# The order of a head's eight query tiles in causal attention beside a projection

### What is the reference?

```python
def _L0_attn_ref(hidden_states, Wq, Wkv, Wo):       # (8, 2048, 4096)
    q = (hidden_states @ Wq).reshape(b, s, NUM_HEADS, HEAD_DIM)   # 32 heads of 128
    kv = hidden_states @ Wkv
    k, v = (kv[..., :HEAD_DIM], kv[..., HEAD_DIM:])
    scores = jnp.einsum('bqhd,bkd->bhqk', q, k) * scale
    bias = slopes[:, None, None] * (pos[None, None, :] - pos[None, :, None]).astype(jnp.float32)
    causal = pos[None, :] <= pos[:, None]
    scores = jnp.where(causal[None, None], scores + bias[None], -jnp.inf)
    attn = jax.nn.softmax(scores, axis=-1)
    out = jnp.einsum('bhqk,bkd->bqhd', attn, v).reshape(b, s, h)
    return out @ Wo

xn = _layernorm(x, axis=-1)
x = x + _L0_attn_ref(xn, ...) + _L0_ffn_ref(xn, ...)
```

### What was edited?

The eight tiles of a head are taken in the order 2, 8, 1, 7, 3, 6, 4, 5 (by place, the first tile is 1). In pass 0 the units of a head so have 2, 8, 1, 7, 3, 6, 4, 5 blocks of keys, in pass 1 they have 10, 16, 9, 15, 11, 14, 12, 13. The query slice, the bias window and the column of the context where a unit is put follow the tile. Neither the number nor the size of any instruction changes, and neither do the buffers and the semaphores.

```diff
+TILES = [1, 7, 0, 6, 2, 5, 3, 4]
+
+
 def blocks_of(u):
 
     c, i = divmod(u, UNITS)
-    return c * NT + i % NT + 1
+    return c * NT + TILES[i % NT] + 1
@@
             elif e[0] == "S":
                 _, n, u, off, w = e
                 c, i = divmod(u, UNITS)
-                h, qt = divmod(i, NT)
+                h = i // NT
+                qt = TILES[i % NT]
                 if off == 0:
                     E.wait_ge(v_q, c * NG + GROUPS.index((1 + h, qt // 4)) + 1)
@@
                 if u >= 2:
                     E.wait_ge(a_e, u - 1)
-                qt = c * NT + i % NT
+                qt = c * NT + TILES[i % NT]
                 at = S - qt * 128 + off
@@
                 for j in range(4):
-                    o = half * 512 + j * 128
+                    o = TILES[half * 4 + j] * 128
                     op = E.mul(cs[h % 2][:, o:o + 128], psV[:, j * 128:(j + 1) * 128],
                                c_rz[4 * (q % 2) + j])
```

### Where does the old version spend its time?

The page is one execution under the profiler, slowest core; times in us unless marked ns, Lnnn a source line. Parts: engine busy times, 40 slices in busy tenths (PEclk is TensorE's granted clock), DMA queues, the critical chain, the costliest instruction groups (busy, mean ns, idle before and its releaser), DMA issues.

```text
span 3253.3 us, 69406 instructions; the slowest of 8 cores (3243.8 to 3253.3 us)
## 1 busy us (share of the span) xinstructions
PE 2958.8 (91%) x25536; PEld 2086.3 (64%) x25536; DVE 1680.9 (52%) x2277; ACT 1478.6 (45%) x2481; POOL 59.5 (2%) x116
## 2 busy tenths in 40 slices
PE   2469999999987999998899999999999989999999
PEld 2335555555546888887465565665655555888888
DVE  3346666566621222212489889898898980111101
ACT  3226666666630011001288888888888881000000
POOL 0000000000000000000000000000000000000000
PEclk7679999999998999999999999999999999999999
DMA  7112222222245776756221211212112115565663
GB/s 208 54 31 49 53 53 41 52 53 49 44 85 131 180 169 150 169 133 157 43 38 28 40 27 28 40 27 40 28 28 40 27 29 100 128 154 136 144 146 103
DMA packets 92659, 263.12 MB, mean 81 GB/s; under 512 B 10416, under 2 KB 76208, under 8 KB 76208
## 3 DMA queue, kind: packets, MB, share of 16 engines
q0 software_dynamic: 16016, 155.76, 26.2%
q1 hardware_dynamic: 39456, 69.35, 7.0%
q10 hardware_dynamic: 36864, 33.57, 3.0%
HBM read 380.83 MB, written 33.55 MB: 127 GB/s over the span
## 4 chain that ended last, share of the span: by engine, by line
PE 81%; issue 6%; ACT 6%; DVE 4%; DMA 2%; ACTq 0%; DVEq 0%; SPq 0%
PE psS L592 27%; PE psQ L509 27%; PE psV L562 7%; PE psS L527 6%; PE psT L536 5%; PE psS L595 3%; ACT R L778 3%; PE psV L509 2%; PE psV L463 1%; DVE QC L694 1%; ACT R L790 1%; DVE QC L610 1%; ACT R L802 1%; DMA QC<-x 1%; PE psT L545 1%
## 5 line engine op out<-in xcount | busy, mean ns | idle before, releaser
L509 PE MATMUL psQ<-xnT,wr 128*128 128x512 bf16 x4480 | 1064.9, 382 | 60.7 <-DVE QC L694 32.1
L592 PE MATMUL psS<-R,QC 128*128 128x256 bf16 x8192 | 939.2, 273 | 2.9 <-DVE zgT L699 2.9
L592 PEld LDWEIGHTS psS<-R,QC 128*128 128x128 bf16 x8192 | 800.6, 98 | 97.6 <-issue 3.9
L718 DVE SCALAR_TENSOR_TENSOR R<-difsb,psS 128x1024 f32<-128x1024 f32 (+7 forms) x768 | 672.9, 904 | 315.0 <-PE psS L527 308.4
L509 PEld LDWEIGHTS psQ<-xnT,wr 128*128 128x128 bf16 x4480 | 415.7, 98 | 500.2 <-issue 96.9
L778 ACT COPY R<-psT 128x1024 bf16<-128x1024 bf16 (+7 forms) x768 | 563.4, 770 | 322.3 <-PE psT L536 321.9
L723 DVE TENSOR_REDUCE att<-R 128x1 f32<-128x128 f32 (+15 forms) x512 | 658.5, 1286 | 54.6 <-DVE R L718 2.3
L731 DVE TENSOR_TENSOR wr<-psS,wr 128x256 f32<-128x256 f32 x256 | 108.1, 424 | 851.9 <-PE psS L595 556.0
L790 ACT ACTIVATE R<-R,att 128x128 bf16<-128x128 f32 (+15 forms) x342 | 416.5, 1218 | 21.7 <-DVE att L723 21.7
L562 PEld LDWEIGHTS psV<-vS,R 128*128 128x128 bf16 x4352 | 271.0, 97 | 210.7 <-issue 152.7
L562 PE MATMUL psV<-vS,R 128*128 128x128 bf16 x4352 | 326.2, 219 | 71.6 <-ACT R L778 68.8
(11 more groups left out here) (114 smaller groups left out, 1070.7 us busy)
## 6 DMA issues: line engine op xcount, KB each, us to landing
wr<-wblk POOLq DMA_DIRECT2D x74, 1024.0 KB, 8.5
R<-wo POOLq DMA_DIRECT2D x32, 2304.0 KB, 18.2
wr<-x SPq DMA_DIRECT2D x256, 128.0 KB, 3.5
out<-wr ACTq DMA_DIRECT2D x256, 128.0 KB, 3.6
QC<-x SPq DMA_DIRECT2D x8, 2048.0 KB, 10.0
xnT<-x SPq DMA_DIRECT2D x6, 2048.0 KB, 10.5
R<-x SPq DMA_DIRECT2D x2, 2048.0 KB, 10.0
difsb<-dif SPq DMA_DIRECT2D x2, 1088.0 KB, 16.8
```

Source lines behind the costliest of these rows:

```text
L509: mm = E.matmul(bank_of(g)[:, :], wslot[b % 2][:, kk, :], xn4[:, half * 4:half * 4 + 4, kk, :], start=(kk == 0), stop=(kk == NK - 1))
L592: E.matmul(ps, qc3[:, k, t * 128:(t + 1) * 128], wo_slot[f % 2][:, k, :], start=(k == 0), stop=False)
L718: E.scalar_tensor_tensor(sp[u % 2][:, off:off + w], dif[:, at:at + w], SLOPES[i // NT], psS[:, o:o + w], ALU.mult, ALU.add).then_inc(v_s, 1)
```

### What were the times without the change?

| what | before |
|---|---|
| time, median of 3 runs | 3256.2 us (3256.09 to 3260.16) |
| time of the profiled execution | 3254.94 us |
| its span, slowest core | 3253.3 us |
| spans of the 8 cores | 3243.8 to 3253.3 us |
| granted TensorE clock, mean of each core | 0.971 to 0.973 |
| PE, DVE, ACT busy over the span | 2958.8, 1680.9, 1478.6 us |
| pass 0, 500 to 700 us: PE, DVE, ACT busy in 200 us | 190.19, 123.62, 130.82 us |
| pass 1, 1900 to 2100 us: PE, DVE, ACT busy in 200 us | 187.84, 179.02, 166.11 us |
| pass 1, `tensor_reduce` of 1152, 1536, 2048 keys | 1.354, 1.753, 2.286 us |
| bias add of 1024, 512, 128 keys (1024 of pass 1) | 1.212, 0.679, 0.28 us |

### What was predicted before the run?

TensorE was taken to bound both passes. Waits of 65 us in pass 1 and 21 us in pass 0 summed to 86 us; some 20 us off left a 66 us gain, so 3190 us, range 3166 to 3226 us.

### Did it help?

The edit saved 1.3% of the run time.

The change made the kernel faster. The ratio of the new time to the old is 0.9865, with a 95% interval of 0.9841 to 0.9888: a median of 3256.6 us over four runs before, and two runs of 3212.97 and 3213.55 us after, a gain of some 44 us. The profiled execution of the change took 3212.97 us, and its slowest core has a span of 3211.4 us; the cores lie between 3199.9 and 3211.4 us, at clocks of 0.971 to 0.973, as before.

A forecast was written before the change was run, and what follows sets the result against it.

The forecast's parts named there:

- TensorE bounds both passes: Both attention passes: TensorE, busy 187.84 of 200 us in pass 1, is the limit; it loses time where VectorE falls behind.
- The two waits of 1.56 and 0.39 us: Pass 1, head's end: value matmuls wait 1.56 us, then the next projection group some 0.4; both go nearly whole, 2.0 us.
- The term of 65 us for pass 1: Pass 1: both waits at a head's end go nearly whole, 2.0 us a head, 65 us for 32 heads.
- some 20 us off the whole: Deduction from the 86 us sum for what stays in pass 0 and new short waits behind units of 15 and 16 blocks.
- About half of 21 us in pass 0: Pass 0: eviction behind the eight-block tile costs 0.66 us a head, 21 us; with five blocks ahead, perhaps half goes.
- The other side: Pass 1, head's first half: eviction and scaling behind long units could lose 83 us against 65, about 3270 us; slower 0.03.

### Why was the prediction right in its direction and too high in its gain?

The main cause of the measured gain is that the value matmuls at the end of each head of pass 1 wait 0.6 us where they waited 1.6 us. VectorE's reciprocals, which ScalarE needs before it scales the contexts and copies the next transposed blocks, now come behind a reduction of 12 blocks and not of 15: ScalarE's wait for them fell from 1.19 to 0.30 us. A head of pass 1 fell by as much, from 34.0 to 33.0 us.

That this loss came from where short operations stand on VectorE, and not from a want of throughput, is shown by a kernel that kept the ascending order and only took the reciprocals ahead of their unit and, in pass 1, the projection's eviction ahead of the reduction: ratio 0.9869 to the kernel before, against 0.9865 for the change, and a head of pass 1 in 32.7 us. That the new order gained in the same way is read from its rows; no run isolates it.

- *TensorE bounds both passes, and it loses time in pass 1 where VectorE falls behind at a head's end.* Right. Over the units with 13 to 16 blocks VectorE runs without a gap, and its lag is felt through the reciprocals and the eviction. The lag itself costs next to nothing: with those two moved it is still there, and TensorE is busy 195.8 of 200 us, since a unit's exponentials are not needed until three steps later.
- *The two waits of 1.56 and 0.39 us are separate and go together, 2.0 us a head.* This step failed, in two ways. They are tied: with the reciprocals alone moved the first wait fell to 0.26 us, the second rose to 1.75 us, and the head stayed at 34.0 us; with the eviction alone moved the first rose to 2.09 us, and the head took 34.2 us. And the second did not go with the change: at the head's end the eviction now comes just in time, but in the first half of the head the next projection group waits 0.42 us for an eviction behind the reduction of 15 blocks. Over 700 us of pass 1 the waits for evictions were 8.6 us before and 9.3 us after.
- *The term of 65 us for pass 1.* This is the term that was mis-sized. A head of pass 1 fell by 1.0 us, not 2.0, so the term measured 33 us by the length of a head, 36 us by a kernel with the new order in pass 1 alone. The first wait kept 0.57 us of its 1.56: 0.30 us of waiting for the reciprocals remains, and then the scaling takes ScalarE 1.14 us, with its two copies behind it. The second wait moved as said. And transposes in the first half now wait 0.22 us for a copy of the finished context. New waits were allowed for, with what stays in pass 0, by some 20 us off the whole; pass 1 alone fell short by 32 us.
- *About half of 21 us in pass 0.* The size is right, 10 us by the length of a head and 7 us by a kernel that kept the ascending order in pass 0 alone; that is in part luck. The unit ahead of the second eviction of a head has five blocks in place of eight, and the wait there fell from 0.66 to 0.40 us, but the unit ahead of the first now has seven in place of four, and the wait there, which the sum left out, rose from 0.27 to 0.40 us (the evictions ended at 513.16 and 511.31 us, and each time the group began 0.36 us later). Together that is 0.13 us a head, 4 us; where the rest came from was not traced. More can be had: with the tiles in the order 3, 4, 5, 6, 7, 8, 1, 2 a head of pass 0 took 20.8 us, against 21.8 us before and 21.5 us with the change.
- *The other side: long units second and fourth might block the first half of the head.* It came true in part. The eviction there stands behind 15 blocks and costs the 0.42 us; the scaling there, behind 9 blocks, is not held up by the reciprocals. The loss can be far larger: an alternating order with 16 and 15 blocks just ahead of the reciprocals took 3353 us, 97 us more than the kernel before. There ScalarE waited 1.3 us for reciprocals twice a head, and VectorE waited 62 us in 700 for exponentials to free a buffer.

The range held the time; the forecast gain of 66 us was half as large again as the measured 44 us.

What stays open is how much of pass 1 is due to the balance of neighbours by itself. With units of 15 and 16 blocks side by side, but 13 and 9 blocks ahead of the reciprocals and 14 and 10 ahead of the evictions, a head of pass 1 took 33.7 us, between 33.0 and 34.0. There ScalarE was late after the unit of 16 blocks, with an exponential of 2.02 us, the scaling and 1.85 us of copies back to back, and the value matmuls waited 0.80 us. No run parted VectorE's share from ScalarE's in it, and none put the two moves and the new order together.

The Trainium skill, page Perfetto Trace Analysis, section Optimization Strategy, says that consistent bubbles on the engine that should be saturated can mean that there is not enough memory for the next tile. Here a bubble of 1.56 us came once in each head, and the run with both moves shows that it shrank to 0.26 us without another buffer, by the place of two instructions in VectorE's queue. The other advice of the same section of the Trainium skill, to find what updates the semaphore and make it start sooner, is what that run did.

### What carries over to other kernels?

On an engine that works in order, look at the short operations with an early consumer, and at what stands just ahead of them: long work whose result is needed steps later can go behind them. If a wait ends at such an operation, look for the next one in the same stretch before you count on the gain; here each of two moves alone gave nothing or next to nothing, and both gave 43 us. Reordering tiles by size can gain as much, but it also moves waits from one deadline to the next, and it matters which size meets which: of two alternating orders one gained 44 us and the other lost 97.

### What did the runs show of the hardware?

From the end of an eviction on VectorE to the start of the matmuls that waited for it there were some 0.36 us: in the kernel before, the eviction of 0.68 us that began at 2034.72 us ended at 2035.40 and the matmuls began at 2035.75; with the reciprocals moved it ended at 2000.06 and they began at 2000.42; with the new order it ended at 1999.35 and they began at 1999.71. So the deadline of an eviction is about a third of a microsecond earlier than its rows suggest, and a copy of ScalarE that the trace named as releaser, as in the last two cases, was not the one waited for: by its semaphores a projection group here does not wait for the copies of the attention. The 0.36 us agree with the Trainium skill, page Perfetto Trace Analysis, section Per-engine timelines, which has the semaphore's propagation behind the end that the profiler reports for VectorE.
